# A leaner inverse transform, and weight-casting copies one at a time and partly later

**Trace summary.** How to read it: one execution, slowest core, us unless ns; L and a number is a source line. 1 busy time by engine, 2 the same in 40 slices (tenths; PEclk the granted TensorE clock), 3 DMA queues, 4 the chain that set the end, 5 groups by cost and what they waited for, 6 DMA issues and landing times.

```text
span 5045.6 us, 105501 instructions; the slowest of 8 cores (5012.1 to 5045.6 us)
## 1 busy us (share of the span) xinstructions
PE 4848.7 (96%) x43360; PEld 4261.6 (84%) x43360; DVE 3204.4 (64%) x3001; ACT 1279.7 (25%) x1543; POOL 1744.3 (35%) x536
## 2 busy tenths in 40 slices
PE   7999997889999999999999999999999999999999
PEld 3788786778888888888888888888888888888888
DVE  6443434658888668687577566566647556756745
ACT  3321211235555211212211211221121221122122
POOL 0110100101000264455455335536435444633443
PEclk9999998999999999999999999999999999999999
DMA  4899999999999743333432222432222243222222
GB/s 126 96 112 86 111 91 162 226 242 240 280 259 247 198 96 92 100 101 100 152 103 76 76 76 76 143 108 77 77 76 76 76 143 110 76 76 76 76 76 93
DMA packets 309658, 616.11 MB, mean 122 GB/s; under 512 B 17088, under 2 KB 200384, under 8 KB 294592
## 3 DMA queue, kind: packets, MB, share of 16 engines
q1 hardware_dynamic: 242944, 498.20, 31.5%
q0 software_dynamic: 66240, 111.16, 19.6%
HBM read 601.95 MB, written 175.11 MB: 154 GB/s over the span
## 4 chain that ended last, share of the span: by engine, by line
PE 78%; DVE 7%; DMA 5%; issue 3%; SPq 2%; another core or an unknown queue 2%; ACT 1%; POOL 1%; DVEq 0%; ACTq 0%; POOLq 0%
PE ps L1997 64%; PE ps L1866 7%; PE ps L1921 4%; DVE MADE L1415 3%; PE ps L1847 2%; DMA gmix<-WS 2%; DMA SLAB<-hmix 1%; SPq L732 1%; PE ps L1880 1%; DVE MTMP L1415 1%; DMA SLABG<-gmix 1%; POOL XF L1013 1%; DVE OUT L1477 0%; DVE OUT L1467 0%
## 5 line engine op out<-in xcount | busy, mean ns | idle before, releaser
L1997 PE MATMUL ps<-HL,SLAB 128*128 128x256 bf16 x30208 | 3304.8, 273 | 14.8 <-DMA SLAB<-hmix 12.4
L1997 PEld LDWEIGHTS ps<-HL,SLAB 128*128 128x128 fp8e4 x30208 | 2958.2, 98 | 361.1 <-issue 16.3
L1129 POOL TENSOR_TENSOR TMP<-REG 128x2048 f32<-128x2048 f32 x208 | 968.4, 4656 | 1766.6 <-DVE HL L1424 1481.6
L1496 DVE TENSOR_TENSOR REG<-REG,ps 128x1024 f32<-128x1024 f32 x912 | 1065.2, 1216 | 705.9 <-PE ps L1997 703.3
L1775 ACT CAST HL<-TMP 128x2048 bf16<-128x2048 f32 x208 | 393.9, 1896 | 1570.7 <-PE ps L1997 1414.9
L1424 DVE TENSOR_TENSOR HL<-TMP,HL 128x2048 bf16<-128x2048 f32 x208 | 580.4, 2791 | 302.3 <-ACT HL L1775 302.2
L1129 POOL TENSOR_TENSOR TMP<-TMP,REG 128x2048 f32<-128x2048 f32 x120 | 594.6, 4955 | 17.8 <-POOL TMP L1129 0.9
L1921 PE MATMUL ps<-HTB,SLABG 128*128 128x256 bf16 x4608 | 512.4, 273 | 31.7 <-DVE OB L1457 13.7
L1921 PEld LDWEIGHTS ps<-HTB,SLABG 128*128 128x128 fp8e4 x4608 | 450.8, 98 | 89.8 <-issue 36.5
L1725 ACT CAST CHUNK<-RAW 128x2048 bf16<-128x2048 fp8e4 x128 | 236.7, 1900 | 78.2 <-DVE MADE L1415 51.4
L1098 POOL DMA_DIRECT2D hmix<-MADE x64 | 54.9, 858 | 542.7 <-DVE MADE L1415 542.7
(11 more groups left out here) (146 smaller groups left out, 2870.8 us busy)
## 6 DMA issues: line engine op xcount, KB each, us to landing
SLAB<-hmix SPq DMA_DIRECT2D x320, 512.0 KB, 3.8
SLAB<-hb SPq DMA_DIRECT2D x96, 512.0 KB, 3.8
SLABG<-gmix SPq DMA_DIRECT2D x84, 512.0 KB, 9.2
hmix<-MADE POOLq DMA_DIRECT2D x64, 640.0 KB, 12.7
RAW<-hb SPq DMA_DIRECT2D x32, 1024.0 KB, 9.1
REG<-xg SPq DMA_DIRECT2D x32, 1024.0 KB, 14.1
SLAB<-w3m SPq DMA_DIRECT2D x56, 512.0 KB, 3.9
xg<-OUT SPq DMA_DIRECT2D x24, 1024.0 KB, 6.9
```

The costliest lines, as they stand in the source:

```text
L1129: gpsimd.tensor_tensor(TMP[m % 2][:], a, REG[src][:, b], ALU.add if sg > 0 else ALU.subtract,).then_inc(g_sum, 1)
L1496: vector.tensor_tensor(blk, blk, pr, ALU.add if sg > 0 else ALU.subtract).then_inc(v_out, 1)
L1997: mm = tensor.matmul(dst[:, TH_F * o:TH_F * (o + 1)], SLAB[k % 4][:, o, kc, :], HL[u.use % 3][:, hl, kc], start=(hl == 0 and kc == 0), sto ...
```

**Old kernel.**

| what | value |
| --- | --- |
| times of three runs | 5045.33, 5145.25 (median), 5332.22 us |
| the profiled execution's own time | 5047.18 us |
| its span | 5045.6 us |
| TensorE busy | 4848.7 us (96%) |
| VectorE busy | 3204.4 us (64%) |
| GpSimd busy | 1744.3 us (35%) |
| ScalarE busy | 1279.7 us (25%) |
| attention, tiles 0 to 7 | about 168 to 840 us of the span |
| later gates with the sums of weights | about 1093 to 1720 us |

**Task.**

```python
# one sequence (batch element) of 2048 x 1024 per core, 8 in all
xn = layernorm(x)
q, k, v = xn @ Wq.T, xn @ Wk.T, xn @ Wv.T
mem = cumsum(fft(k) * fft(v), axis=sequence)
att = ifft(mem * conj(fft(q))).real
h = silu(xn @ w1.T * s1) * (xn @ w2.T * s2)       # w: ternary, 4096 x 1024
h = gelu(h @ h1.T * sh1)                          # 4096 x 4096, exact gelu
h = gelu(h @ h2.T * sh2)
y = x + att + h @ w3.T * s3                       # 1024 x 4096
```

**Change tried.** Three things change. The inverse's even frequencies are split in two kinds, those divisible by four and those that leave two: each kind is computed once for a quarter of the positions in the row, and VectorE adds or subtracts the second kind in an extra instruction, so that an "even" bank takes 12 matmuls for its output pair of strips where a bank had 24 before, and an "odd" one still takes 24. A bank is now released only when both outputs of its pair of banks are done. A casting copy is issued only when the one ahead of it has landed; 23 are issued in attention (2, then 3 a tile) where all 32 were, and the other nine beside the first nine chunks of weight sums. The sums behind the first product of a step of the later gates go from 4 to 3, which makes 21 a step in place of 22.

```diff
--- before.py
+++ after.py
@@ -90,7 +90,8 @@
 
 MADE_GROUPS = ((0, 5, 0, 10), (5, 5, 10, 16), (10, 5, 16, 24), (15, 5, 24, 30))
 
-SUMS_BEHIND = (4, 3, 3, 3, 4, 3, 2)
+SUMS_BEHIND = (3, 3, 3, 3, 4, 3, 2)
+COPIES_BEHIND = (2, 3, 3, 3, 3, 3, 3, 3)
 LAST_HALVES = (1, 0)
 LAST_ORDER = ((6, 0, 5, 2, 1, 3, 4), (6, 4, 2, 5, 3, 1, 0))
 
@@ -120,7 +121,7 @@
     fwd = np.zeros((2, 512, 512))
     inv = np.zeros((2, 512, 512))
     for par in range(2):
-        f = 2 * np.arange(256) + par
+        f = np.concatenate((4 * np.arange(128), 4 * np.arange(128) + 2)) if par == 0 else 2 * np.arange(256) + 1
         ang = 2 * np.pi * np.outer(e, f) / N
         fwd[par, :, :256] = np.cos(ang)
         fwd[par, :, 256:] = -np.sin(ang)
@@ -278,6 +279,7 @@
     KVQ = "kvq"
     NP = 4
     NINV = 4
+    PART_AT = (0, 2, 1, 3)
     LAST = NP * NT_A
     cast_jobs = (("w3", w3c, w3b, KC, 128 * 4096),)
     cast_step = {name: max(1, (4 << 20) // (inner * 4)) for name, _, _, _, inner in cast_jobs}
@@ -410,12 +412,12 @@
                 bank_use(("q", n), v_f, n + 1)
                 if c == 0 and t > 0:
                     for i in range(NINV):
-                        bank_use(("inv", NINV * (t - 1) + i), v_y, 2 * (NINV * (t - 1) + i) + 2)
+                        bank_use(("inv", NINV * (t - 1) + i), v_y, 2 * (NINV * (t - 1) + (i | 1)) + 2)
                 if c == 1 and t + 1 < NT_A:
                     bank_use(("st", t + 1), v_var, t + 2)
         for i in range(NINV):
             m = NINV * (NT_A - 1) + i
-            bank_use(("inv", m), v_y, 2 * m + 2)
+            bank_use(("inv", m), v_y, 2 * (m | 1) + 2)
 
         attention_banks = {u % 8: freed[u] for u in range(len(freed) - 8, len(freed))}
 
@@ -744,7 +746,7 @@
                     m = NINV * t + i
                     sync.wait_ge(v_y, 2 * m + 2)
                     sync.dma_start(
-                        out=part_scr.rearrange("(h c p) t -> c p h t", h=2, p=128)[i][:, :, t * TA:(t + 1) * TA],
+                        out=part_scr.rearrange("(h c p) t -> c p h t", h=2, p=128)[PART_AT[i]][:, :, t * TA:(t + 1) * TA],
                         in_=YB[i % 2][:],
                     ).then_inc(d_part[i % 2], 16)
 
@@ -1033,8 +1035,8 @@
 
             def cast_weights(job):
                 layer, og, hf = job // 16, job % 16 // 2, job % 2
-                if job > 1:
-                    gpsimd.wait_ge(d_cb[job % 2], 16 * (job // 2))
+                if job > 0:
+                    gpsimd.wait_ge(d_cb[(job - 1) % 2], 16 * ((job + 1) // 2))
                 gpsimd.dma_start(
                     out=hb[layer][og][:, 8192 * hf:8192 * hf + 8192],
                     in_=(h1c, h2c)[layer][og][:, 8192 * hf:8192 * hf + 8192],
@@ -1042,15 +1044,13 @@
 
             sum_x(0)
             sum_sq(0)
-            cast_weights(0)
-            cast_weights(1)
+            for i in range(COPIES_BEHIND[0]):
+                cast_weights(i)
             for t in range(1, NT_A):
                 sum_x(t)
                 sum_sq(t)
-                for i in range(4):
-                    cast_weights(4 * t - 2 + i)
-            for i in range(2):
-                cast_weights(4 * NT_A - 2 + i)
+                for i in range(COPIES_BEHIND[t]):
+                    cast_weights(sum(COPIES_BEHIND[:t]) + i)
 
 
             def load_w(s):
@@ -1099,6 +1099,8 @@
 
                 for g in range(2):
                     store_made(g)
+                if sum(COPIES_BEHIND) + c < N_CAST:
+                    cast_weights(sum(COPIES_BEHIND) + c)
                 for g in range(2, 4):
                     store_made(g)
 
@@ -1249,18 +1251,24 @@
             def inverse_out(t):
                 for i in range(NINV):
                     m = NINV * t + i
-                    b = halves(bank("inv", m))
-                    vector.wait_ge(p_inv, m + 1)
+                    even = halves(bank("inv", m - m % 2))
+                    odd = halves(bank("inv", m | 1))[:, i % 2]
+                    vector.wait_ge(p_inv, (m | 1) + 1)
                     if m > 0:
                         vector.wait_ge(v_y, 2 * m)
                     vector.tensor_tensor(
-                        XE[:], XT[t % 3][:, i::4], b[:, 0].unsqueeze(1).to_broadcast([128, 2, TA]), ALU.add,
+                        XE[:], XT[t % 3][:, PART_AT[i]::4], even[:, 0].unsqueeze(1).to_broadcast([128, 2, TA]), ALU.add,
                     ).then_inc(v_xe, 1)
-                    vector.wait_ge(v_xe, m + 1)
+                    vector.wait_ge(v_xe, 2 * m + 1)
+                    vector.tensor_tensor(
+                        XE[:], XE[:], even[:, 1].unsqueeze(1).to_broadcast([128, 2, TA]),
+                        ALU.add if i % 2 == 0 else ALU.subtract,
+                    ).then_inc(v_xe, 1)
+                    vector.wait_ge(v_xe, 2 * m + 2)
                     if m >= 2:
                         vector.wait_ge(d_part[i % 2], 16 * (m // 2))
-                    vector.tensor_tensor(YB[i % 2][:, 0], XE[:, 0], b[:, 1], ALU.add).then_inc(v_y, 1)
-                    vector.tensor_tensor(YB[i % 2][:, 1], XE[:, 1], b[:, 1], ALU.subtract).then_inc(v_y, 1)
+                    vector.tensor_tensor(YB[i % 2][:, 0], XE[:, 0], odd, ALU.add).then_inc(v_y, 1)
+                    vector.tensor_tensor(YB[i % 2][:, 1], XE[:, 1], odd, ALU.subtract).then_inc(v_y, 1)
 
             def combos(t, ks):
 
@@ -1873,13 +1881,17 @@
                 tensor.wait_ge(v_ll, NP * (t + 1))
                 for i in range(NINV):
                     b = halves(take_bank("inv", NINV * t + i))
-                    for par in range(2):
-                        rows = (2 * par, 2 * par + 1, 4 + 2 * par, 5 + 2 * par)
+                    for h in range(2):
+                        if i % 2 == 0:
+                            par, js, col = 0, (h, 2 + h), i // 2 * 128
+                        else:
+                            par, js, col = 1, (0, 1, 2, 3), (i // 2 + 2 * h) * 128
+                        rows = [2 * par + j % 2 + 4 * (j // 2) for j in js]
                         for k, (inv, sp) in enumerate(((IH, LH), (IL, LH), (IH, LL))):
-                            for j in range(4):
+                            for n, j in enumerate(js):
                                 mm = tensor.matmul(
-                                    b[:, par], inv[:, par, j, i * 128:(i + 1) * 128], sp[:, rows[j]],
-                                    start=(k == 0 and j == 0), stop=(k == 2 and j == 3))
+                                    b[:, h], inv[:, par, j, col:col + 128], sp[:, rows[n]],
+                                    start=(k == 0 and n == 0), stop=(k == 2 and n == len(js) - 1))
                     mm.then_inc(p_inv, 1)
 
             fold(0, 0)
```

**After the run.** The kernel needs nearly the same time, 0.45% more.

The kernel became slightly slower: 5069.95 us (median of 12 runs) beside 5077.12 us for the kernel before (12 runs), and a ratio of 1.0045, 95% interval 1.0034 to 1.0057. The medians hold runs in which one die ran at a lower clock; the ratio leaves them out, and so it is the number to read. The profiled execution took 5064.15 us (span 5062.6 us) beside 5047.18 us.

What follows compares the result with a forecast made beforehand. Attention was taken as bound by TensorE, with waits put down to the DMA queues. About 80 us gained there, less 35 to 40 us charged in the later gates, leaves about 40 us off the 5045.6 us span: 5005 us, range 4945 to 5095.

Steps and rivals of the forecast that it cites:

- Attention gains about 80 us: Attention: removed inverse matmuls (21 us), waits of 33.2 and 15.5 us and some 12 us of lower clock give about 80 us.
- What made the gain: Attention's DMA queue: with three copies a tile, one in flight, work falls from about 68 to 51 us, fitting a 72 us tile.
- two copies in flight: Attention: two casting copies always in flight, a copy landing in 32.5 us and x in 55.2 us, were blamed for TensorE's waits.
- The 192 inverse matmuls less: Attention, TensorE: 24 of 96 inverse matmuls a tile removed, 192 in all, saving 21 us, all on the path.
- 33.2 us and 15.5 us of waits: Attention: TensorE's five waits for the next tile's statistics and one for a bank VectorE frees behind a store, both taken as gone.
- 12 us of clock: Attention, TensorE: some 12 us of lower clock taken as gone, from 76.49 against 74.00 us busy over five tiles.
- less 3: Attention: VectorE's 32 extra additions are off the path, but for some 3 us before the last bank is free.
- The given-back term: Later gates: nine copies moved there bring 9 x 17 = 153 us of queue time, mostly absorbed; 35 to 40 us charged.
- deep weight prefetch and one sum fewer a step: Later gates: these two were to absorb most of the nine copies' 153 us of queue time.
- The stores of sums queue behind a copy: Later gates: stores of weight sums wait behind a casting copy, a reason for the 35 to 40 us charged; no size of its own.
- One sum fewer a step helps: Later gates: one weight sum fewer a step helps absorb the copies' queue time; no size of its own.
- The rival that I named: Gates stage: DMA has no room, the 153 us come in full, less attention's 80: 5120 us; no chance of its own given.

**Why the prediction was right in its range and wrong in its direction.**

The forecast was 5005 us, 40 us less than the kernel before, as the sum of 80 us gained in attention and 35 to 40 us given back in the later gates. Measured was a kernel 0.45% slower (ratio 1.0045, interval 1.0034 to 1.0057; about 23 us). The time lay within the range of 4945 to 5095 us, and within 2% was the likeliest outcome given, but the direction was wrong. The range held it because it was 150 us wide, not because the sum was near: the term for the later gates was some 45 us too small (35 to 40, measured 82.4 net).

The main cause of the outcome: the nine casting copies that moved from attention into the later gates cost 95.5 us there, which is more than the 79.5 us that attention gained. With those nine copies cut to a sixteenth of their columns, and all else as after the change, the later gates fell from 708.4 to 612.9 us and the kernel took 4974.58 us, 72.6 us less than the profiled execution of the kernel before. A second pair of kernels, with 22 sums a step, gives 97.5 us for the same copies: the later gates took 626.4 us with all copies in attention and 723.9 us with the nine beside them.

Point by point:

- Attention gains about 80 us: right, 79.5 us in the median of the cores, and 87.6 us between the two slowest ones. From the second on, all tiles went to 71.60 us without a wait, at full clock.
- What made the gain: with four copies a tile the queues' work doesn't fit a tile of 72 us, with three it does. That part is right: before, a tile of 82 us had a DMA share of 0.95, 78 us of work, and after the change one of 71.60 us has 0.91, 65 us. I put a copy at about 17 us of queue time, an upper estimate; over three tiles in the middle of attention it was 15.5 us before (0.746 x 249 us for 12 copies) and 15.9 us after (0.664 x 215 us for 9). I also gave weight to two copies in flight, which held the load of x up to 55.2 us; with two in flight and three a tile the load still took 51.4 us and attention still ended at 750.0 us. The limit of one in flight was worth nothing there.
- The 192 inverse matmuls less are 21 us, all on the path: true only together with the fewer copies. The new inverse alone moved the end of attention by 0.6 us, from 829.5 to 828.9, since the copies set the tile's length and TensorE got its saving back as waits; on top of the fewer copies it was worth 20.0 us (770.0 to 750.0). The fewer copies alone, with the old inverse, gave 59.5 us (829.5 to 770.0), for which I had put 33.2 us and 15.5 us of waits and 12 us of clock, less 3.
- The given-back term, 35 to 40 us: this step failed. I said that deep weight prefetch and one sum fewer a step would absorb most of the nine copies' queue time. They absorbed little: the stage grew by 82.4 us net. It had a DMA share of 0.98 before (627 us) and 1.01 with the copies narrowed (614 us). The full copies brought 120 us of queue time (378 against 258 us in the queue that carries the copies and the stores of sums), and the stage was 97 us longer than with the copies narrowed, on the slowest core of each. Prefetch didn't hide it: the gates' weights landed in 13.6 us in place of 8.9, the stores of sums in 23.6 in place of 12.7, TensorE waited 43.0 us for weights in place of 19.0, and its granted clock sank to 0.80 in the worst 100 us, where it was busy 59.08 us of 100.
- "The stores of sums queue behind a copy": that happens (VectorE waited 55.6 us for stores), but how much of the cost it makes isn't shown. TensorE's own loads, which are on the other queue, account for 66 of the 97 us by its waits (82.0 us, and 15.9 with the copies narrowed). With each of the nine copies cut in four and put between the stores, the stores landed in 17.5 us and the stage still took 706.3 us; but GpSimd then waited 235.2 us for quarters to land and issued the stores late, so this doesn't settle it.
- One sum fewer a step helps: right, and worth 15.5 us (723.9 us with 22, 708.4 us with 21), or 13.5 us where no full copies run beside the stage (626.4 and 612.9). It is inside the net 82.4 us: 95.5 us of cost, less 13.1.
- The rival that I named, that the gates' DMA has no room and the 153 us come in full, was the nearer one, with too large a size: a copy was 13.4 us of queue time in this stage, not 17, and some 25 of the 120 us found room.

One sentence of the Trainium skill bears on this, in "DMA: Bandwidth & Descriptors", section "Issuing engines are not separate DMA queues": DMAs from different issuing engines end up on the same 16 DMA engines and interleave. The trace agrees: the copies are issued by GpSimd, and the gates' weights, issued by SyncE on the other queue, took 13.6 us beside them and 7.9 us with the copies narrowed.

What stays open: by which way the copies' bytes cost the later gates their time, the share of the DMA engines that TensorE's loads lose or the order in GpSimd's queue, is split by no run. The first gates' 6.9 us and the hidden layers' 3.1 us weren't traced to a cause. The hidden layers took 3327 to 3336 us in six of the seven changed kernels' profiles, those with three copies a tile in attention, and 3321.4 us with the new inverse alone and four copies a tile; the waits for their first weights (20.1 us after the change, 12.4 before) are a part of that.

**What to carry to other kernels.**

When a transfer is moved from one stage to another, add its queue time to the receiving stage's DMA share times length: if that share is already about 1.0, charge most of it (97 of 120 us in this one stage), however small TensorE's waits for DMA look (24 us of 627 before). And a saving on an engine that something else paces is worth nothing until the pacing is gone (0.6 us alone, 20 us after), so two parts of a change should be priced in that order, not added up.

**What the hardware showed that was not expected.**

A casting copy (4 MB of fp32 read, 1 MB of fp8 written) takes 41.6 us to land beside the later gates and 21.7 us in attention, but no more queue time: 13.4 us in the gates and 15.9 us in attention. Its landing time tells how crowded the queues are, not what it costs. And the load of x could go from 21.7 to 51.4 us without any effect on the tiles' 71.60 us: a long landing is not a sign of a limit by itself, as the same 55.2 us before the change had made me think.
